# Ternary weights in pairs of tiles ahead of a state-space mixer, and a split of the last output weights in two halves

**Profile.** One profiled execution on the slowest core, in us unless ns is written; L12 is line 12 of the kernel. 1 busy time (PEld: TensorE's weight loads), 2 busy tenths in 40 slices (PEclk: granted clock), 3 DMA queues, 4 the chain that ended last, 5 costly groups with the idle time before them and its releaser, 6 DMA issues.

```text
span 1595.4 us, 24890 instructions
## 1 busy us (share of the span) xinstructions
PE 1564.7 (98%) x8188; PEld 1234.8 (77%) x8188; DVE 1322.1 (83%) x1835; ACT 1176.4 (74%) x2878; POOL 1067.2 (67%) x686
## 2 busy tenths in 40 slices
PE   6999999999999999999999999999999999999998
PEld 5678777778777877777777877787777877777776
DVE  7972777788988898888988898888988898888986
ACT  5412598868888588868887688858887688858885
POOL 0910278866877577866877577757876577756777
PEclk9999999999999999999999999999999999999999
DMA  7000244433333333332333433322343333333331
GB/s 285 1 27 34 93 121 129 124 94 93 120 120 107 111 120 120 120 95 83 120 120 107 124 118 120 121 90 89 119 126 111 117 108 120 120 93 104 120 113 67
DMA packets 112256, 172.45 MB, mean 108 GB/s; under 512 B 10400, under 2 KB 44192, under 8 KB 112128
## 3 DMA queue, kind: packets, MB, share of 16 engines
q1 hardware_dynamic: 112128, 170.87, 34.1%
HBM read 150.64 MB, written 20.19 MB: 107 GB/s over the span
## 4 chain that ended last, share of the span: by engine, by line
PE 61%; DVE 9%; ACT 7%; DMA 6%; POOL 3%; issue 2%; SPq 2%; DVEq 0%; ACTq 0%
PE ps L917 34%; PE ps L978 5%; PE ps L980 5%; PE ps L979 5%; PE ps L933 5%; DMA parked<-x_blocks 3%; DMA c_row<-decays 2%; PE ps L937 2%; DVE cv L1217 2%; ACT dec L1120 2%; DVE wo_lo L1309 2%; PE ps L951 1%; DVE xdt L1281 1%; PE ps L961 1%; POOL dec L1463 1%
## 5 line engine op out<-in xcount | busy, mean ns | idle before, releaser
L1463 POOL TENSOR_TENSOR dec<-dec,cb 128x768 f32<-128x768 f32 x256 | 488.1, 1907 | 221.9 <-ACT dec L1130 220.9
L1217 DVE SCALAR_TENSOR_TENSOR cv<-ps,par,cv 128x510 f32<-128x510 f32 (+2 forms) x456 | 339.6, 745 | 121.6 <-ACT cv L1104 110.8
L917 PE MATMUL ps<-xn_hi,w_hi 128*128 128x512 f32 x1152 | 323.6, 402 | 4.7 <-POOL w_lo L1453 3.5
L1120 ACT ACTIVATE dec<-c_row,tok_g 128x128 f32<-128x128 f32 x1024 | 325.4, 392 | 0.0
L917 PE MATMUL ps<-xn_lo,w_hi 128*128 128x512 f32 x1152 | 316.7, 397 | 0.0
L917 PE MATMUL ps<-xn_hi,w_lo 128*128 128x512 f32 x1152 | 316.1, 396 | 0.0
L917 PEld LDWEIGHTS ps<-xn_hi,w_lo 128*128 128x128 f32 x1152 | 217.2, 189 | 52.6
L917 PEld LDWEIGHTS ps<-xn_lo,w_hi 128*128 128x128 f32 x1152 | 216.5, 188 | 52.9
L917 PEld LDWEIGHTS ps<-xn_hi,w_hi 128*128 128x128 f32 x1152 | 209.1, 188 | 49.6 <-POOL w_lo L1453 6.3
L1453 POOL TENSOR_TENSOR w_lo<-w_raw,w_hi 128x512 fp32r<-128x512 f32 x142 | 187.3, 1319 | 39.8 <-ACT w_hi L1077 39.8
L1472 POOL TENSOR_TENSOR g_lo<-zs,g_hi 128x512 fp32r<-128x512 f32 x94 | 142.5, 1516 | 105.1 <-ACT g_hi L1141 105.1
(11 more groups left out here) (160 smaller groups left out, 2532.9 us busy)
## 6 DMA issues: line engine op xcount, KB each, us to landing
c_row<-decays SPq DMA_DIRECT2D x128, 512.0 KB, 4.2
w_raw<-w_in SPq DMA_DIRECT2D x145, 260.0 KB, 3.5
wo_raw<-w_out SPq DMA_DIRECT2D x32, 513.0 KB, 3.8
parked<-x_blocks SPq DMA_DIRECT2D x62, 256.0 KB, 3.4
x_rows<-parked SPq DMA_DIRECT2D x248, 64.0 KB, 2.0
raw_g<-w_gate SPq DMA_DIRECT2D x4, 688.0 KB, 10.4
raw_u<-w_up SPq DMA_DIRECT2D x4, 688.0 KB, 14.7
raw_d<-w_down SPq DMA_DIRECT2D x3, 768.0 KB, 18.0
```

What stands on the lines that cost most here:

```text
L917: mm = pe.matmul(ps[:, t % 3, :], w[:, tile % 2, k, :], v[:, k, n * HT:(n + 1) * HT], start=(w is w_hi and v is xn_hi and k == 0), stop=(w ...
L1120: down = act.activation(dec[:, d, 2 * b + e, 2 * z, :], c_row[:, u % 2, e, c:c + P], ACT.Relu, bias=c_g[:, t, h:h + 1], scale=-1.0)
L1217: tap = dve.scalar_tensor_tensor(out=cur, in0=taps_view(ps[:, t % 3, :], 0, S - d), scalar=par[:, tile, 3 - d:4 - d], in1=cur, op0=ALU.mul ...
L1463: pool.tensor_tensor(v, v, cb[:, 2 * n + b, :, :].rearrange("p c l -> p (c l)") .unsqueeze(1).to_broadcast([P, 2, 3 * P]), ALU.mult).then_ ...
```

**Starting point.**

| what | value |
|---|---|
| median of 3 runs | 1596.61 us (1596.05 to 1600.23) |
| profiled execution: its own time, its span | 1597.16 us, 1595.4 us |
| TensorE matmul busy | 1564.7 us, 98% |
| VectorE busy | 1322.1 us, 83% |
| ScalarE busy | 1176.4 us, 74% |
| GpSimd busy | 1067.2 us, 67% |
| granted TensorE clock, mean | 0.999 of full speed |
| first piece of the chain that ended last | 162.51 us |

**Task.**

```python
def _bitlinear(x, w):
    scale = jnp.mean(jnp.abs(w))
    q = jnp.round(jnp.clip(w / (scale + EPS), -1.0, 1.0))
    return x @ (q * scale).T

def _L0_ffn_ref(h, w_gate, w_up, w_down):     # h (4, 256, 512), I = 1376
    inter = _bitlinear(h, w_gate) * _bitlinear(h, w_up)
    return _bitlinear(inter, w_down)

xn = _layernorm(x)
x = x + _L0_attn_ref(xn, ...) + _L0_ffn_ref(xn, w_gate, w_up, w_down)
```

**Modification.** The ternary weights of gate and up are made two tiles at a time from the third tile on, with `d_u` and `d_l` as scratch; gate and up alternate. GpSimd makes four down tiles instead of eight, and VectorE makes seven, spread over steps 9 to 11. The projection of dt is ordered in parts that need the low part of the tokens last; the first two gate tiles come ahead of the first two up tiles; the total of the up weights follows the first gate tile, that of the down weights step 5. ScalarE's early work is reordered, VectorE sums one up piece instead of two, and the softplus steps move behind the first down product's start. In the mixer's last group, the low part of the last output weights is made in two halves with other work between them.

```diff
-        POOL_TILES = 8
+        POOL_TILES = 4
...
-                    pe.wait_ge(s_asum, (4, 6, 10)[m])
+                    pe.wait_ge(s_asum, (4, 7, 11)[m])
...
-                def project_dt(n):
-                    pe.wait_ge(s_dtlo, 1)
-                    pe.wait_ge(s_xlo, 4 * (n + 1))
-                    for w, v in ((w_hi, xn_hi), (w_hi, xn_lo), (w_lo, xn_hi)):
...
+                def project_dt(n, part):
+                    if part == 0:
+                        pe.wait_ge(s_dthi, 1)
+                        pe.wait_ge(s_xhi, 4 * (n + 1))
+                    if part == 1:
+                        pe.wait_ge(s_dtlo, 1)
+                    if part == 2:
+                        pe.wait_ge(s_xlo, 4 * (n + 1))
+                    w, v = ((w_hi, xn_hi), (w_lo, xn_hi), (w_hi, xn_lo))[part]
...
-                project_dt(0)
+                project_dt(0, 0)
+                project_dt(0, 1)
                 total(0)
-                project_dt(1)
+                project_dt(0, 2)
+                for part in range(3):
+                    project_dt(1, part)
+                gate_or_up(0, False)
                 total(1)
-                for e in range(EV):
...
-                    if e == 1:
+                gate_or_up(1, False)
+                gate_or_up(0, True)
+                gate_or_up(1, True)
+                for e in range(2, EV):
+                    gate_or_up(e, False)
+                    gate_or_up(e, True)
+                    if e == 5:
                         total(2)
...
+                root(0)
+                high_part(0)
+                high_part(1)
...
+                root(1)
+                sum_piece(0, 0)
+                high_part(2)
+                sum_piece(0, 1)
+                high_part(3)
+                high_part(4)
+                sum_piece(0, 2)
+                high_part(5)
+                high_part(6)
+                high_part(7)
+                sum_piece(0, 3)
+                for c in range(3):
                     sum_piece(1, c)
-                for c in range(4):
-                    sum_down(c)
...
+                    if e == 12:
+                        act.wait_ge(s_ddve, 1)
+                        act.activation(d_l[:, :], d_u[:, :], ACT.Ln).then_inc(s_dact, 1)
...
+                    if e < 4:
+                        sum_down(e)
...
-                def ternary(i, ms=(0, 1)):
...
+                def ternary(m, lo, hi, before, done):
+
+                    cols = slice(lo * P, min(hi * P, I))
+                    width = min(hi * P, I) - lo * P
+                    less = (d_u, d_l)[m][:, 0:KC * width].rearrange("p (k f) -> p k f", k=KC)
+                    raw, q = ((raw_g, qg), (raw_u, qu))[m]
+                    if before:
+                        dve.wait_ge(s_q, before)
+                    dve.tensor_scalar(less, raw[:, :, cols], nthr[:, m:m + 1], None,
+                                      ALU.is_lt).then_inc(s_below, 1)
+                    dve.wait_ge(s_below, done)
+                    dve.scalar_tensor_tensor(out=q[:, :, cols], in0=raw[:, :, cols], scalar=thr[:, m:m + 1],
+                                             in1=less, op0=ALU.is_gt, op1=ALU.subtract).then_inc(s_q, hi - lo)
...
-                STEPS = {0: (2, 3), 1: (4, 5, 6, 7), 2: (8,), 3: (9,)}
+                STEPS = {0: (0, 1), 1: (2, 3), 2: (4, 5, 6, 7), 3: (8, 9)}
+                DOWN_TERNARY = {9: (4, 5), 10: (6, 7), 11: (8, 9, 10)}
...
+                    up = e % 2 == 0
+                    lo = e + 2 if up else e + 3
+                    if lo < IT:
+                        ternary(1 if up else 0, lo, min(lo + 2, IT), 2 * lo - (0 if up else 2),
+                                lo + (4 if up else 3))
+                    if e >= 1:
+                        for i in DOWN_TERNARY.get(e, ()):
+                            down_ternary(i)
...
-                    if e == 1:
+                    if e == 5:
                         threshold(2)
-                    if e in (8, 9):
-                        dt_step(e - 8)
...
-                split_out(g, 3)
+                split_out(g, 3, (0,))
                 times_dt(g, 15)
                 gate_y(g, 14)
+                split_out(g, 3, (1,))
                 tail_gather(g, 21)
```

More of the change, by code:

```diff
@@ L372, in total @@
                 def total(m):
-                    pe.wait_ge(s_asum, (4, 6, 10)[m])
+                    pe.wait_ge(s_asum, (4, 7, 11)[m])
                     if m == 1:
-                        pe.wait_ge(s_asum_up, 2)
+                        pe.wait_ge(s_asum_up, 1)
                     for c in range(4):
@@ L380, in total @@
                     mm.then_inc(s_tot, 1)
-                def project_dt(n):
-                    pe.wait_ge(s_dtlo, 1)
-                    pe.wait_ge(s_xlo, 4 * (n + 1))
-                    for w, v in ((w_hi, xn_hi), (w_hi, xn_lo), (w_lo, xn_hi)):
[L386 to L390, removed]
+                def project_dt(n, part):
[7 more added lines that the diff above has]
+                    w, v = ((w_hi, xn_hi), (w_lo, xn_hi), (w_hi, xn_lo))[part]
+                    for k in range(KC):
+                        mm = pe.matmul(ps[:, n, :], w[:, 1, k, :], v[:, k, n * HT:(n + 1) * HT],
+                                       start=(part == 0 and k == 0), stop=(part == 2 and k == KC - 1))
+                    if part == 2:
+                        mm.then_inc(s_dproj, 1)
@@ new lines, in quantized, with gate_or_up @@
+                def quantized(e, up):
+                    if e < 2:
+                        return e + (3 if up else 1)
+                    first, pair = e - e % 2, min(2, IT - (e - e % 2))
+                    return 2 * first + (2 if up else 1) * pair
+                def gate_or_up(e, up):
+                    n, i, m = e // IT, e % IT, rows(e)
+                    q, bank, done = (qu, 4, s_up) if up else (qg, 2, s_gp)
+                    if e >= 2:
+                        pe.wait_ge(s_prod, e - 1)
+                    if n == 0:
+                        pe.wait_ge(s_q, quantized(e, up))
+                    for k in range(KC):
+                        for v in (xn_hi, xn_lo):
+                            mm = pe.matmul(ps[0:m, bank + e % 2, :], q[:, k, i * P:i * P + m],
+                                           v[:, k, n * HT:(n + 1) * HT],
+                                           start=(k == 0 and v is xn_hi), stop=(k == KC - 1 and v is xn_lo))
+                    mm.then_inc(done, 1)
@@ L470, in sum_down, with root, high_part @@
                     if c == 0:
-                        act.wait_ge(s_asum, 6)
+                        act.wait_ge(s_asum, 7)
                     act.activation(in_lo[:, lo:hi, :], raw_d[:, lo:hi, :], ACT.Abs,
                                    accum_out=asum[:, 2, c:c + 1]).then_inc(s_asum, 1)
-                for h in range(2):
+                def root(h):
                     act.wait_ge(s_stat, 10 * h + 9)
                     act.activation(std[:, 4 * h:4 * h + 4], std[:, 4 * h:4 * h + 4], ACT.Sqrt).then_inc(s_std, 1)
+                def high_part(t):
+                    act.wait_ge(s_xt, t + 1)
+                    act.activation(xn_hi[:, :, t * P:(t + 1) * P],
+                                   ps[:, 2 + t % 4, :].rearrange("p (k t) -> p k t", k=KC),
+                                   ACT.Copy).then_inc(s_xhi, 1)
+                root(0)
+                high_part(0)
+                high_part(1)
                 act.wait_ge(s_dt, 16)
@@ L507, in _ @@
                         act.wait_ge(s_prod, u + 1)
-                        if u == 0:
-                            act.wait_ge(s_asum, 10)
+                        if u in (0, 3, 6, 9):
+                            act.wait_ge(s_asum, 8 + u // 3)
                         if u == IT:
@@ L530, in _ @@
                         act.activation(a_neg[:, :], dtp[:, 1:2], ACT.Exp).then_inc(s_dact, 1)
-                    if e == 9:
-                        act.wait_ge(s_ddve, 1)
-                        act.activation(d_l[:, :], d_u[:, :], ACT.Ln).then_inc(s_dact, 1)
                     if 0 <= e - 17 < TRANSPOSES:
@@ L649, in dt_step, with down_ternary @@
                     op.then_inc(s_ddve, 1)
-                STEPS = {0: (2, 3), 1: (4, 5, 6, 7), 2: (8,), 3: (9,)}
[L654 to L657, removed]
-                threshold(0)
-                ternary(0, (0,))
+                def down_ternary(i):
+                    dve.wait_ge(s_thr, 9)
+                    if i >= POOL_TILES + 2:
+                        dve.wait_ge(s_vd, i - POOL_TILES - 1)
+                    dve.tensor_scalar(less(i), raw_d[:, i, :], nthr[:, 2:3], None,
+                                      ALU.is_lt).then_inc(s_vbelow, 1)
+                    dve.wait_ge(s_vbelow, i - POOL_TILES + 1)
+                    dve.scalar_tensor_tensor(out=qd[:, i, :], in0=raw_d[:, i, :],
+                                             scalar=thr[:, 2:3], in1=less(i), op0=ALU.is_gt,
```

(24 more changed lines are left out.)

**Effect.** New time over old: 0.9974, so close to no change.

| what | before | after |
|---|---|---|
| median (8 runs each) | 1596.87 us (1595.96 to 1600.23) | 1593.19 us (1592.17 to 1595.16) |
| ratio | 1 | 0.9974, 95% interval 0.9964 to 0.9985 |
| profiled execution: time, span | 1597.16, 1595.4 us | 1595.16, 1593.4 us |
| first matmul of the mixer in it | 162.56 us | 158.97 us |

What follows compares the result with a forecast made beforehand. TensorE was taken to set the pace ahead of the mixer. Gains of 1.2 + 3.3 + 2.1 = 6.6 us, less some 0.8 us for GpSimd's remaining tiles, gave 5.8 us: 1590.8 us, range 1587.3 to 1595.0.

Steps and rivals of the forecast that it cites:

- TensorE sets the pace ahead of the mixer: Before the mixer: the chain of waits reaches the mixer through its first projection, with TensorE held up in few places.
- The start: First gate matmul: at about 26.7 instead of 28.9 us; the displaced total costs 0.95 us back, about 1.2 us net.
- The waits on the product: Feed-forward part: four TensorE waits, 3.3 us, where VectorE takes 4.9 us a tile against 3.7; most should go.
- A paired step beside GpSimd: VectorE's step with paired tiles and half of GpSimd's tiles gone: about 4.3 us beside GpSimd, about 3.2 undisturbed.
- The width of the pairs: VectorE's comparisons: 512 columns take 0.49 us alone, 1024 columns 0.76 alone, so pairing tiles lightens its load.
- The reciprocal behind the first addition: Down product: the reciprocal's 7.8 us with the multiply fit between two additions ten microseconds apart, removing a 2.1 us wait.
- GpSimd's remaining tiles: Before the mixer: waits still caused by GpSimd's remaining four tiles take some 0.8 us off the gain.
- its way to the other side: First down product: VectorE's seven tiles beside GpSimd cost some 3.2 us each, up to 14 us more wait, about 1601 us.
- The end doesn't move: Kernel's end: should not move, as TensorE has one wait after 1555 us, ahead of the split weights.

Runs made afterwards that it cites:

- the split alone: Kernel before, with only the split of the last output weights made in two halves: 1597.12 us against 1597.73, ratio 0.9998.
- the old kernel with GpSimd's operations packed: Kernel before, GpSimd making its eight down tiles with one operation each instead of three: 1593.68 us, ratio 0.9974.

**Why the prediction was right in its direction and short in its size.**

The main cause of the measured 3.7 us is that GpSimd no longer competes with VectorE while VectorE feeds the gate and up products. Before, GpSimd made down weights ternary from 39.5 us on, a step of VectorE took 4.9 us instead of 3.4, and TensorE, which needs 3.7, lost 4.6 us in steps 2 to 12, counted by the gaps between the starts of its matmuls. After, GpSimd starts at 55.7 us with half the tiles, and that loss is 0.5 us: 4.2 us gained. Moving the reciprocal gave 2.1 us more, and new waits beside GpSimd's remaining work took 2.8 us back. The proof is the old kernel with GpSimd's down tiles merely zeroed early: a step took 3.39 us, no such wait was left, and the time was 1590.76 us against 1597.51. The pairs of weight tiles that gave the change its name are not the cause: with every pair made as two narrow instructions the changed kernel took 1593.77 us, ratio 0.9976 against 0.9974. How much of the relief is GpSimd's later start and how much its halved number was not tried apart.

Point by point:

- *TensorE sets the pace ahead of the mixer, and what it gains there reaches the end.* Right: the mixer began 3.59 us earlier, the medians differ by 3.68 us, though the start of a profile varies by some 2 us, so that the close match is partly luck.
- *The start gives about 1.2 us, the first gate matmul coming at 26.7 us.* Wrong. It came at 27.80 instead of 28.90 us, 1.1 us earlier and not 2.2, and the second total (0.81 us) now stands behind it, followed by a wait of 0.2 us for the first product, which VectorE makes behind the first pair. About 0.1 us is left in these two profiles. Over four profiles of each order the gate matmuls of step 2 begin 0.4 us later for the same work, and profiles of one order differ by 2 us, so no gain can be seen. TensorE had no listed wait between 20.3 and 28.9 us before the change, so there was little but the moved total to take out of that stretch. The first four projections of dt started 0.46 us apart in both profiles.
- *The waits on the product, 3.3 us, mostly go.* Right, and mis-sized: by TensorE's starts they were 4.6 us, of which 4.2 us went, since a wait costs more than the idle time the profile lists for it (four were listed with 0.6 to 0.9 us, and 0.8 to 1.2 us was lost at each). A paired step beside GpSimd took 3.75 us (from 56.52 to 60.27 us), not the 4.3 of the forecast.
- *The width of the pairs is part of the relief.* Wrong: a clean step is 3.3 us with pairs and 3.38 us without. The forecast set the wide comparison at 0.76 us against two at 0.49 (the 0.76 was a multiply of that width; the comparison then took 0.75), and did not look at how closely the narrow ones start: from 30.71 to 32.83 us two comparisons and two combined operations took 2.12 us, and a wide pair takes 2.05.
- *The reciprocal behind the first addition removes 2.1 us.* Right for the changed kernel: the loss there fell from 2.4 to 0.3 us, and putting the reciprocal back ahead of that addition brought a wait of 4.6 us and 1599.09 us. In the old kernel it was the first addition of the down product that stood behind the reciprocal (at 94.47 us), and not the second, as the prediction says. Its ten microseconds lie between the moment the first addition can be made and the moment the second is due; the two are due five apart, and after the change TensorE lost its 0.3 us at the second. In the old kernel the same loss was a consequence of contention too: it went when GpSimd was out of the way, with the order untouched.
- *GpSimd's remaining tiles cost some 0.8 us.* This is the step that failed most. The waits came to about 3.1 us: 2.2 for VectorE's last down tiles, 0.3 at the second addition, 0.6 at the product of step 14. Four of VectorE's seven down tiles, from 68.9 to 80.3 us, ran beside GpSimd, their pairs of operations taking 1.6 to 3.1 us instead of 1.2. The longest of them ran not beside GpSimd's down tiles, which were done at 76.7 us, but beside the low parts of the mixer's weights that GpSimd makes right behind them, until 79.8 us; the prediction left these out. With GpSimd's down tiles cut to one operation each, so that its low parts came earlier too, all these waits vanished, the stretch from step 2 to the mixer was 2.9 us shorter, and the kernel took 1588.88 us. How much of the 3.1 us is due to the tiles and how much to the low parts was not tried apart. That VectorE's seven down tiles fall into GpSimd's time is what the prediction named as its way to the other side, with a wait of up to 14 us; 3.1 us, about a fifth, came of it. The time given there does not follow from its terms: 14 us of which half is slack leave 7 us, which on the forecast of 1590.8 us make about 1598 us and not 1601.
- *The end doesn't move.* Right: the split alone took 1597.12 us, ratio 0.9998 (0.9988 to 1.0007).

The sum in short: 0.1 + 4.2 + 2.1 gained, 2.8 given back in new waits on down tiles and step 14, makes 3.6 us (the 0.3 us at the addition is already taken off the 2.1). That the time still fell into the range has some luck in it: the start and the remaining GpSimd work came out 3.1 us worse than forecast, and product waits 0.9 us larger than priced made up for a part of that.

The Trainium skill's page "SBUF — State Buffer", section "SBUF: two separate sides", says that VectorE and GpSimd share one pair of ports as an exclusive lock: a VectorE instruction in a two-port mode, or one with two SBUF inputs while the GpSimd operation reads SBUF, contends for it with GpSimd's operation, and the one that comes second waits for the whole instruction. The traces agree in kind: in the old kernel one of the two comparisons of a step went from 0.49 to 1.51 us and one of the two combined operations from 0.75 to 1.17 us, while the product, which reads PSUM, stayed at 0.74 us beside GpSimd and without it. Not every instruction with two SBUF inputs was stretched: the subtraction that makes `in_lo` mostly stayed at 0.67 to 0.68 us in the same steps, and which of the two engines waited there these rows do not show.

**What to carry to other kernels.**

Before an engine's instructions are made wider, compare the same instruction with and without its neighbour at work: here the whole loss of 7 us was competition, and width was worth under 0.1 us a step. Work moved off GpSimd onto VectorE pays in full only if no other work of GpSimd runs at the time of the moved part, its next job included (3.1 us were lost to that here); place the two apart in time. A wait's price is read from the starts of the waiting engine, ahead of and behind it, not from its listed idle time alone.

**What the runs showed of the hardware.**

TensorE's granted clock fell to 0.50, the 1.2 GHz level, behind some waits and not behind others of the same length. Behind 4.6 us (the changed kernel with the reciprocal put back) it stood at 0.50 for 5.7 us, and behind 2.5 us (the old kernel with GpSimd's operations packed) for about 6 us. Behind three waits of up to 0.5 us each, with a matmul or two between them, it stood at about half from 85.0 to 88.4 us in the changed kernel with narrow instructions, and did not fall behind the same three waits in the changed kernel itself. The rows below, narrow first, hold the stretch, its length, the busy time of PE, PEld, DVE, ACT and POOL with their instructions, the granted clock, the DMA share and GB/s:

```profile
82.00:88.50 6.50, 5.47 (x15) 3.86 (x16) 6.39 (x8) 1.89 (x2) 0.00 (x0) 0.74 0.01 3
```

```profile
82.00:88.50 6.50, 5.00 (x20) 3.27 (x19) 6.36 (x10) 2.76 (x3) 0.00 (x0) 1.00 0.03 9
```

Behind the wait of 2.8 us near the end it fell in the kernel after and not in the one in which GpSimd's down tiles were cut to one operation each; the kernel after first:

```profile
1559.00:1562.00 3.00, 3.00 (x8) 1.98 (x10) 1.88 (x3) 3.00 (x7) 2.14 (x3) 0.50 0.00 0
1562.00:1565.00 3.00, 3.00 (x18) 1.90 (x19) 0.00 (x0) 3.00 (x11) 2.68 (x3) 0.50 0.00 0
```

```profile
1554.90:1558.00 3.10, 3.10 (x23) 2.10 (x24) 1.88 (x3) 3.10 (x8) 2.22 (x3) 1.00 0.00 0
```

From the mixer's first matmul to the end, the profiled executions took 1431.4 to 1434.4 us: 1431.4 us in the one whose mean clock was 1.000, and 1434.4 us in the profile after, whose clock stood at 0.50 from 1559 to 1565 us. In the other kernels with such a stretch of some 3 us, the one before among them, it was 1432.2 to 1433.3 us; one without it took 1432.8 us, so the clock is not all of the spread. A difference of this size between two profiles need not be the change's.

GpSimd's zeroing of eight tiles from 33.3 to 37.6 us, which only writes, left VectorE's instructions nearly as they were: of the two comparisons in that time one took 0.83 us and one 0.48, and the combined operations took 0.73 to 0.75 us. GpSimd's operations that read and write stretched single instructions of both kinds to 1.5 us and more.
